# A two-layer transformer sandwich on one core: separate instruction orders for fill, steady part and drain

## The chip, the core and the metric

The kernel runs on one core of a Trainium2 chip. The core has five engines with queues of their own: PE (TensorE, matrix products), DVE (VectorE), ACT (ScalarE), POOL (GpSimd) and SP, which here only issues DMAs. Each engine takes its instructions strictly in the order in which the program lists them, and waits on semaphores that other engines count up. The metric is the device time of one execution in microseconds (us), lower is better; a result is the median of several runs.

## The reference

The input is 8 sequences of 1024 tokens with 128 channels. Four sublayers follow each other, each of the form `x = x + layernorm(f(layernorm(x)))`:

```
A: linear attention: qkv projection, rotary turn of q and k, random features
   phi = exp(W t - |t|^2/2) per head, S = sum_l phi_k v, out = (phi_q S) / (phi_q sum phi_k), output projection
B: token-shift mix with the previous token, r = sigmoid(xr Wr), k = relu(xk Wk)^2, out = r * (k Wv)
C: gated linear recurrence h_t = lam_t h_(t-1) + Bu_t over the sequence, y = H Wc + u * Dp
X: mixture of experts: 8 routed experts (top 2, softmax weights) of width 176 and a shared one of width 352,
   each silu(x wg) * (x wu) @ wd; computed densely, the routing weights multiply the hidden layer
```

## The kernel before

Tokens are cut into 16 blocks of 512 (`NB`, `TB`), two to a sequence. A block passes through the stages front (qkv of A), key (features of k and the state S), query (features of q, division, output projection), mix (B), rec (C), route (input of X and routing logits), x (the experts) and out (its norm and residual). The program is one software pipeline of 23 iterations, i = -6 to 16: in iteration i the experts work on block i, route on i+1, rec on i+2, mix on i+3, query on i+4, key on i+5, front on i+6, out on i-1 (`lags`). So iterations -6 to -1 fill the pipeline, 0 to 11 are full or nearly so, 12 to 16 drain it.

Each engine has one function `iteration(i, par)`, called for all 23, whose list of calls is the order of its instructions; `early` and `late` switch a few places for the first and last blocks. The experts' hidden layer has 1760 rows, cut into 14 chunks (`NJ`). A chunk on PE is `x_hidden_pe`: three products into a gate bank (L892 to L894) and three into an up bank (L900 to L902), and `x_down_pe`: the product with `wd` (L915) for the chunk two places earlier. Between them ACT makes silu of the gate (`sil`, L936), DVE multiplies it with the up half (`gu`, L951), and POOL multiplies that with the routing weights (L961). Chunks are numbered by their place k in the order; the last two downs of a block are issued in the next iteration (`x_tail_pe`).

There are eight PSUM banks of 128x512. Gates and ups go round in banks 1 to 3, the downs add up in bank 4, the features of k and q use banks 2, 5, 0 and 6 (`FB`), and the rest shares 0, 5, 6 and 7. Before PE overwrites a bank it waits until the engine that reads the old content is done; these waits are written out by hand at each place (`a_bank_pe` and the `after(pe, ...)` lines), as counts that follow from the lags.

Each norm is `stats` on DVE (four BN_STATS and five small operations), `root` on POOL (four small operations), then `normalise` on DVE (L212) ahead of a sublayer, or `apply` on ACT (L227) behind it, after which POOL adds the residual (L237). The expert weights are needed as the sum of two parts (`hi` in the rounded format and `lo`, the rest): DVE makes them once, during the fill (`split_w`: L1365 and L1367), from `wstage`, which is loaded twice and then serves as buffer for the chunks' products. The output of a block is written by a DMA on SP after its last residual, X's.

Of the kernel before, what the change touches and what calls it, by code (L numbers as in the profile page):

```python
# [7 lines left out]
F32 = mybir.dt.float32  # L8
# [4 lines left out]
P = 128  # L13
B, L, D = 8, 1024, 128
TB = 512
# [37 lines left out]
def build(nc, x, wqkv, wout, consts, s1c, s23, scl, wr, wk, wv, mu, wlb, bl, wc, dp, gate, wg, wu, wd, out):  # L53
    ctx = ExitStack()
    with ctx:
# [80 lines left out]

        def blocks(n):

            return min(max(n, 0), NB)
# [21 lines left out]
        def root(pool, ready, done, m, r, n, b, par, eps=LN_EPS):  # L161

            pool.wait_ge(ready, b + 1)
# [26 lines left out]
        def early(b, lag):  # L190

            return b <= lag

# [4 lines left out]
        def stats(dve, n, b, par, src, seen, done, ready=None):  # L198

            if ready is not None:  # L200
                dve.wait_ge(ready, b + 1)
# [5 lines left out]
        def normalise(dve, ph, n, b, par, dst):  # L207

            dve.wait_ge(ph.rs, 4 * b + 4)
# [6 lines left out]
        def transpose(pe, ph, b, src, bank=banks[0]):  # L216
            pe.wait_ge(ph.xn, b + 1)
            for i in range(TPB):
                ins = pe.transpose(bank[:, i * P:(i + 1) * P], src[:, i, :], ident)  # L219
            ins.then_inc(ph.tr, 1)  # L220

        def apply(act, ph, n, b, par, y, dst):

            act.wait_ge(ph.yrs, 4 * b + 4)
# [53 lines left out]
        def a_banks(b):  # L278

            if early(b, LF - 1):  # L280
                return banks[4], banks[5:7], banks[1:3], banks[3]
            return banks[0], banks[5:7], banks[5:7], banks[0]

        def a_front_pe(pe, b):
            if not early(b, LF - 1):
                after(pe, a_eq, NG * blocks(b - LF + LQ + 1))
                after(pe, a_den, blocks(b - LF + LQ + 1))
            transpose(pe, A, b, xna, a_banks(b)[0])

        def a_products_pe(pe, b, n):  # L290

            m = 2 - 2 * n
            if n == 0:
                after(pe, A.xt, b + 1)
                after(pe, b_kr, blocks(b - LF + LB + 1))
                after(pe, c_bu, blocks(b - LF + LC + 1))
                after(pe, a_rot, 4 * b)
                after(pe, x_cw, blocks(b - LF + 1))
                after(pe, a_eq, NG * blocks(b - LF + LQ + 1))
                after(pe, a_ek, NG * blocks(b - LF + LK + 1))  # L300
            elif not early(b, LF - 1):
                after(pe, a_rot, 4 * b + 2)
            else:
                after(pe, Bp.xt, blocks(b - LF + LB + 1))
                if b == 0:
                    pe.wait_ge(s_sorf_v, 3)
# [1261 lines left out]
```

## Time and profile before

| | us |
|---|---|
| median of 3 runs (1007.35 to 1008.59) | 1008.46 |
| the profiled execution | 1006.91 |
| its span, first to last instruction | 1005.1 |
| PE busy in the span | 898.3 |
| DVE, POOL, ACT busy | 749.2, 529.4, 480.5 |

The profile shows which engine was busy when, and what ended each engine's idle time. A matmul's shown duration overlaps the next one's, so that the distance between the starts of two neighbours says more of what PE takes than their durations: the six 512-column products of a chunk start 0.23 us apart, but each is shown as about 0.40 us.

### The profile page before, as it was taken

The page shows a single profiled execution, that of the slowest core. Times are in us where ns is not written, and L with a number is a line of the kernel's source. Part 1 is how long each engine was busy: PE and PEld are TensorE (multiplying, and loading weights), DVE is VectorE, ACT ScalarE, POOL GpSimd, SP SyncE. Part 2 cuts the span into 40 slices and gives each one's busy share as a digit, 9 for nine tenths or more (in the row PEclk, how much of TensorE's full clock was granted, in tenths as well). Part 3 has the DMA queues.
Part 4 walks back from the last instruction along what each step waited for, and adds up shares of the span by engine and source line. Part 5 has one row for each costly group of instructions (what it writes and reads, how often), then busy time and mean ns, then how long its engine had stood idle before and what let it go on. Part 6 is the DMA issues. An engine that isn't in the chain of part 4 may idle for free.

```text
span 1005.1 us, 20281 instructions
## 1 busy us (share of the span) xinstructions
PE 898.3 (89%) x7236; PEld 696.4 (69%) x7236; DVE 749.2 (75%) x2371; ACT 480.5 (48%) x952; POOL 529.4 (53%) x775
## 2 busy tenths in 40 slices
PE   4765765899999999999999999999999998999995
PEld 2443444587776868686886868686877777878885
DVE  3467777887988797978888787979787878675442
ACT  2233344445546454555456454555455455454342
POOL 1013243266573737375573827374565747666554
PEclk9979877799999999999999999999999999999998
DMA  8210000000000000000000000000000000000000
GB/s 240 76 37 1 1 2 0 2 1 2 11 2 9 4 2 11 2 12 1 12 2 11 2 2 11 2 12 2 11 2 12 1 11 1 12 1 12 11 12 10
DMA packets 15572, 14.28 MB, mean 14 GB/s; under 512 B 1392, under 2 KB 13168, under 8 KB 15344
## 3 DMA queue, kind: packets, MB, share of 16 engines
q1 hardware_dynamic: 15472, 12.99, 4.4%
q8 instruction: 57, 0.93, 0.4%
q14 instruction: 43, 0.35, 0.1%
HBM read 8.80 MB, written 4.19 MB: 13 GB/s over the span
## 4 chain that ended last, share of the span: by engine, by line
PE 54%; DVE 18%; ACT 12%; issue 10%; POOL 5%; DMA 0%; POOLq 0%; ACTq 0%; SPq 0%; DVEq 0%
PE bank L915 10%; PE bank L900 3%; PE bank L892 3%; PE bank L902 3%; PE bank L901 3%; PE bank L894 3%; PE bank L308 3%; PE bank L893 3%; PE bank L219 3%; PE bank L310 3%; ACT qphi L506 2%; DVE gu L951 2%; ACT sil L936 2%; PE bank L368 2%; DVE xnb L212 2%
## 5 line engine op out<-in xcount | busy, mean ns | idle before, releaser
L961 POOL TENSOR_TENSOR wstage<-gu,cw 128x512 f32<-128x512 f32 x176 | 225.2, 1283 | 83.2 <-DVE gu L951 70.3
L915 PEld LDWEIGHTS bank<-wd_sb,wstage 128*128 128x128 f32 (+1 forms) x1792 | 231.9, 192 | 27.5 <-POOL wstage L961 7.6
L915 PE MATMUL bank<-wd_sb,wstage 128*128 128x128 f32 (+1 forms) x1792 | 238.1, 277 | 5.7 <-POOL wstage L961 5.6
L936 ACT ACTIVATE sil<-bank 128x512 f32<-128x512 f32 (+1 forms) x224 | 131.3, 592 | 195.6 <-PE bank L894 194.7
L951 DVE TENSOR_TENSOR gu<-bank,sil 128x512 f32<-128x512 f32 x176 | 120.1, 688 | 136.6 <-PE bank L902 83.2
L892 PE MATMUL bank<-xh,wg_lo 128*128 128x512 f32 (+1 forms) x224 | 113.3, 506 | 2.2 <-DVE gu L951 2.2
L900 PE MATMUL bank<-xh,wu_lo 128*128 128x512 f32 (+1 forms) x224 | 90.7, 405 | 3.4 <-ACT sil L936 3.4
L164 POOL TENSOR_TENSOR nx_n<-nx_m,mhalf 128x4 f32<-128x4 f32 x16 | 3.2, 198 | 165.5 <-DVE nx_m L159 165.5
L894 PE MATMUL bank<-xh,wg_hi 128*128 128x512 f32 (+1 forms) x224 | 88.7, 396 | 0.0
L901 PE MATMUL bank<-xl,wu_hi 128*128 128x512 f32 (+1 forms) x224 | 88.6, 396 | 0.0
L893 PE MATMUL bank<-xl,wg_hi 128*128 128x512 f32 (+1 forms) x224 | 88.4, 395 | 0.0
L902 PE MATMUL bank<-xh,wu_hi 128*128 128x512 f32 (+1 forms) x224 | 88.3, 394 | 0.0
L506 ACT ACTIVATE qphi<-bank 128x512 f32<-128x512 f32 x64 | 33.1, 603 | 59.6 <-PE bank L396 59.6
L468 DVE RECIPROCAL dx<-bank 128x512 f32<-128x512 f32 x16 | 53.6, 3350 | 7.9 <-PE bank L404 7.9
L900 PEld LDWEIGHTS bank<-xh,wu_lo 128*128 128x128 f32 (+1 forms) x224 | 41.7, 186 | 22.5 <-ACT sil L936 13.6
L892 PEld LDWEIGHTS bank<-xh,wg_lo 128*128 128x128 f32 (+1 forms) x224 | 42.1, 188 | 20.4 <-issue 13.5
L902 PEld LDWEIGHTS bank<-xh,wu_hi 128*128 128x128 f32 (+1 forms) x224 | 41.6, 186 | 10.3
L894 PEld LDWEIGHTS bank<-xh,wg_hi 128*128 128x128 f32 (+1 forms) x224 | 41.7, 186 | 10.2
L901 PEld LDWEIGHTS bank<-xl,wu_hi 128*128 128x128 f32 (+1 forms) x224 | 41.7, 186 | 9.2
L951 DVE TENSOR_TENSOR wstage<-bank,sil 128x512 f32<-128x512 f32 (+1 forms) x48 | 32.7, 685 | 20.4 <-issue 19.3
L893 PEld LDWEIGHTS bank<-xl,wg_hi 128*128 128x128 f32 (+1 forms) x224 | 42.3, 189 | 5.7 <-issue 4.8
L498 ACT ACTIVATE kphi<-bank 128x512 f32<-128x512 f32 x64 | 33.0, 600 | 21.3 <-PE bank L357 21.3
(220 smaller groups left out, 1950.1 us busy)
## 6 DMA issues: line engine op xcount, KB each, us to landing
out<-xres SPq DMA_DIRECT2D x16, 256.0 KB, 2.3
cst<-consts SPq DMA_DIRECT2D x1, 1024.0 KB, 7.3
wstage<-wg SPq DMA_DIRECT2D x1, 880.0 KB, 4.7
wstage<-wu SPq DMA_DIRECT2D x1, 880.0 KB, 4.4
wd_sb<-wd SPq DMA_DIRECT2D x1, 832.0 KB, 6.9
xres<-x SPq DMA_DIRECT2D x2, 256.0 KB, 4.1
wqkv_sb<-wqkv SPq DMA_DIRECT2D x1, 320.0 KB, 4.6
cst<-consts SPq DMA_DIRECT2D x1, 102.0 KB, 2.7
```

The source lines that it names most:

```text
L468: dve.reciprocal(den[:, :], banks[0][:, :]).then_inc(a_den, 1)
L506: act.activation(qphi[:, g, :], banks[FB[g]][:, :], ACT.Exp).then_inc(a_eq, 1)
L892: pe.matmul(gate_bank(k)[0:m, :], wg_lo[:, c], xh[:, par, :], start=True, stop=False)
L893: pe.matmul(gate_bank(k)[0:m, :], wg_hi[:, c], xl[:, par, :], start=False, stop=False)
L894: pe.matmul(gate_bank(k)[0:m, :], wg_hi[:, c], xh[:, par, :], start=False, stop=True).then_inc(x_g, 1)
L900: pe.matmul(up_bank(k)[0:m, :], wu_lo[:, c], xh[:, par, :], start=True, stop=False)
L901: pe.matmul(up_bank(k)[0:m, :], wu_hi[:, c], xl[:, par, :], start=False, stop=False)
L902: pe.matmul(up_bank(k)[0:m, :], wu_hi[:, c], xh[:, par, :], start=False, stop=True).then_inc(x_u, 1)
L915: ins = pe.matmul(banks[4][:, i * P:(i + 1) * P], src[:, i * P:(i + 1) * P], wd_sb[0:m, j, :], start=(k == 0 and i == 0), stop=True, skip_ ...
L936: act.activation(sil[0:m, k % 2, :], gate_bank(k)[0:m, :], ACT.Silu).then_inc(x_sil, 1)
L951: dve.tensor_tensor(dst, up_bank(k)[0:m, :], sil[0:m, k % 2, :], ALU.mult).then_inc(x_gu, 1)
L961: pool.tensor_tensor(gc[:, k % 3, :], gu[:, j % 2, :], cw[:, par, :], ALU.mult).then_inc(x_gc, 1)
```

## The change

Nothing of what is computed changes, and every DMA stays in SP's list as it was. Each engine's `iteration` becomes three functions, `fill` (i = -6 to -1), `steady` (0 to 11) and `drain` (12 to 16), each with an order of its own:

```diff
-        def together(eng, iteration):
-            for i in range(-LF, NB + 1):
-                iteration(i, i % 2)
+        def together(eng, fill, steady, drain):
+            for i in range(-LF, 0):
+                fill(i)
+            for i in range(0, NB - LQ):
+                steady(i)
+            for i in range(NB - LQ, NB + 1):
+                drain(i)
```

PE's waits for banks are no longer written by hand: a table holds, for each bank, the semaphore and count that tell that it was read last, set where the bank is filled and asked where it is overwritten.

```diff
+        emptied = {}
+        def bank_pe(pe, k):
+            if k in emptied:
+                after(pe, emptied[k][0], emptied[k][1])
...
+            g, u = gate_bank(k), up_bank(k)
+            bank_pe(pe, g)
...
+            emptied[g] = (x_sil, n + 1)
+            bank_pe(pe, u)
...
+            emptied[u] = (x_gu, n + 1)
```

The two halves of the expert weights are made by ACT and POOL, in iterations -3 and -2, instead of DVE; the norm ahead of A moves from DVE to ACT (`normalise_act`), and one iteration ahead of its use; and the residual of X is added by POOL one iteration later (`done_b = out_b - 1`).

```diff
+        def normalise_act(act, ph, n, b, dst):
+            par = b % 2
+            act.wait_ge(ph.rs, 4 * b + 4)
+            after(act, ph.tr, b)
+            for i in range(TPB):
+                ins = act.activation(dst[:, i, :], tile(xres, b, i), ACT.Identity, scale=n.r[:, par, 1, i:i + 1],
+                                     bias=n.r[:, par, 2, i:i + 1])
+            ins.then_inc(ph.xn, 1)
...
+        def split_hi_act(act, n):
+            act.wait_ge(l_up if n else l_gate, 16)
+            act.activation((wu_hi if n else wg_hi)[:, :], wstage[:, :], ACT.Copy).then_inc(s_wsplit, 1)
+        def split_lo_pool(pool, n):
+            hi, lo = (wu_hi, wu_lo) if n else (wg_hi, wg_lo)
+            pool.wait_ge(s_wsplit, 2 * n + 1)
+            pool.tensor_tensor(lo[:, :], wstage[:, :], hi[:, :].bitcast(F32), ALU.subtract).then_inc(s_wsplit, 1)
```

On PE, at the seam between two steady iterations, before: the end of the keys' features, the two left-over downs, the transposes of `xnb`, and the state of the keys (eight rows, of which two are shown); the query's features follow these.

```order
L357 MATMUL bank<-fs,k_sq 128x128 x4
L915 MATMUL bank<-wd_sb,wstage 128x128 x8
L219 MATMUL bank<-cst,xnb 128x128 x4
L368 MATMUL bank<-kphi,vals 32x128 x4
L372 MATMUL bank<-kphi,ones 32x128 x4
```

The same place now: one down, the transposes, the query's features (`q_lin`, `q_sq`), and then the state.

```order
L346 MATMUL bank<-fs,k_sq 128x128 x4
L912 MATMUL bank<-wd_sb,wstage 128x128 x4
L236 MATMUL bank<-cst,xnb 128x128 x4
L384 MATMUL bank<-q_lin,fl 128x512 x4
L387 MATMUL bank<-q_sq,fs 128x512 x4
L358 MATMUL bank<-kphi,vals 32x128 x4
L362 MATMUL bank<-kphi,ones 32x128 x4
```

The query's features moved ahead of the state, and so closer to the keys' features, whose banks they overwrite; the second left-over down stands behind the first gate and up products now, ahead of `cexp`'s transposes.

A little later on PE, before: the first chunk's up products, the transposes of the routing weights (`cexp`), the two products of the query with the state (`sbd`), B's key product (`wk_sb`), and C's input (`wlb_sb`).

```order
L902 MATMUL bank<-xh,wu_hi 128x512
L843 MATMUL bank<-cst,cexp 128x128 x4
L404 MATMUL bank<-qphi,sbd 32x512 x4
L411 MATMUL bank<-qphi,sbd 32x512 x4
L611 MATMUL bank<-xk,wk_sb 128x512
L676 MATMUL bank<-ut,wlb_sb 32x256 x4
```

The same place now:

```order
L896 MATMUL bank<-xh,wu_hi 128x512
L912 MATMUL bank<-wd_sb,wstage 128x128 x4
L848 MATMUL bank<-cst,cexp 128x128 x4
L236 MATMUL bank<-cst,xnc 128x128 x4
L397 MATMUL bank<-qphi,sbd 32x512 x4
L402 MATMUL bank<-qphi,sbd 32x512 x4
L665 MATMUL bank<-ut,wlb_sb 32x256 x4
```

A down and the transposes of `xnc` now stand between the first chunk and the query's products, and B's key product moved behind the second chunk.

On POOL at the end of iteration -2, before: the root for B's next norm (`nb`), and then the residuals of B and C (`tmpb`, `tmpc`); the residual of A stands earlier, behind its own root.

```order
L164 TENSOR_TENSOR nb_n<-nb_m,mhalf 128x4
L165 TENSOR_SCALAR nb_r<-nb_m 128x4
L167 TENSOR_TENSOR nb_r<-nb_r,mhalf 128x4
L169 TENSOR_TENSOR nb_r<-nb_n,nb_r 128x4
L237 TENSOR_TENSOR xres<-xres,tmpb 128x512
L237 TENSOR_TENSOR xres<-xres,tmpc 128x512
```

The same place now: the residuals of A, C and B, and then that root.

```order
L256 TENSOR_TENSOR xres<-xres,tmpa 128x512
L256 TENSOR_TENSOR xres<-xres,tmpc 128x512
L256 TENSOR_TENSOR xres<-xres,tmpb 128x512
L172 TENSOR_TENSOR nb_n<-nb_m,mhalf 128x4
L173 TENSOR_SCALAR nb_r<-nb_m 128x4
L175 TENSOR_TENSOR nb_r<-nb_r,mhalf 128x4
L177 TENSOR_TENSOR nb_r<-nb_n,nb_r 128x4
```

The root, and with it DVE's norm of the next block for B, which is now the last work of DVE's fill iteration instead of the first of the next, moved behind all residuals of the iteration.

## Rows read from the trace of the kernel before

**Rows 1.** The page: PE's busy tenths and its granted clock in 40 slices of the span

```profile
PE   4765765899999999999999999999999998999995
...
PEclk9979877799999999999999999999999999999998
```

**Rows 2.** Windows by stage: stretch, length, busy (instructions) per engine, clock, DMA share, GB/s

```profile
0.00:189.82 189.82, 120.00 (x1210) 79.13 (x1210) 125.08 (x377) 64.68 (x132) 51.95 (x110) 0.83 0.16 47
189.82:750.74 560.92, 544.26 (x4524) 422.97 (x4522) 467.81 (x1474) 297.29 (x591) 329.14 (x480) 1.00 0.02 6
750.74:801.42 50.68, 47.27 (x306) 37.09 (x304) 39.01 (x129) 25.45 (x53) 30.45 (x45) 0.97 0.02 6
801.42:846.91 45.49, 42.56 (x280) 34.08 (x279) 34.32 (x97) 25.48 (x51) 28.81 (x39) 1.00 0.02 7
846.91:889.53 42.62, 40.24 (x265) 33.64 (x264) 30.15 (x111) 21.61 (x43) 27.06 (x36) 1.00 0.03 7
```

**Rows 3.** Timeline of PE in one steady iteration: start, duration, instruction, idle before

```profile
415.66 0.60 PE L843 MATMUL bank<-cst,cexp 128*128 128x128 f32 x4
416.86 1.06 PE L404 MATMUL bank<-qphi,sbd 128*32 128x512 f32 x8 [0.60 <-DVE sbd L459]
417.74 1.04 PE L411 MATMUL bank<-qphi,sbd 128*32 128x512 f32 x8
418.95 1.10 PE L611 MATMUL bank<-xk,wk_sb 128*128 128x512 f32 x2 [0.17 <-ACT cw L850]
...
422.51 0.40 PE L894 MATMUL bank<-xh,wg_hi 128*96 128x512 f32 x1
423.18 0.47 PE L900 MATMUL bank<-xh,wu_lo 128*96 128x512 f32 x1 [0.27 <-ACT sil L936]
...
457.04 1.05 PE L915 MATMUL bank<-wd_sb,wstage 128*128 128x128 f32 x8
458.27 0.50 PE L892 MATMUL bank<-xh,wg_lo 128*128 128x512 f32 x1 [0.18 <-DVE gu L951]
...
462.43 0.40 PE L357 MATMUL bank<-fs,k_sq 32*128 32x128 f32 x8
462.76 2.23 PE L915 MATMUL bank<-wd_sb,wstage 128*128 128x128 f32 x16
465.28 0.63 PE L219 MATMUL bank<-cst,xnb 128*128 128x128 f32 x4 [0.29 <-DVE xnb L212]
```

**Rows 4.** What PE waited for in the fill: total, times, longest (us)

```profile
PE bank L219 <- DVE xna L212: 20.0, 4, 11.0
PE bank L219 <- DVE xnb L212: 19.1, 4, 6.8
```

**Rows 5.** Timeline of DVE in the fill: B's norm, blocks 0, 2 and 3

```profile
65.02 1.11 DVE L212 TENSOR_SCALAR xnb<-xres,nb_r 128x128 f32<-128x128 f32 x4 [1.85 <-POOL nb_r L169]
...
135.58 3.00 DVE L212 TENSOR_SCALAR xnb<-xres,nb_r 128x128 f32<-128x128 f32 x4 [2.02 <-POOL nb_r L169]
...
179.03 2.99 DVE L212 TENSOR_SCALAR xnb<-xres,nb_r 128x128 f32<-128x128 f32 x4 [1.84 <-POOL nb_r L169]
```

**Rows 6.** Timeline of ACT at the seam of rows 3

```profile
462.97 2.06 ACT L498 ACTIVATE kphi<-bank 128x512 f32<-128x512 f32 x4 [1.56 <-PE bank L357]
```

**Rows 7.** Timeline of POOL beside the middle one of rows 5

```profile
135.49 1.26 POOL L237 TENSOR_TENSOR xres<-xres,tmpb 128x512 f32<-128x512 f32 x1
```

**Rows 8.** Timeline of DVE in iteration -1: two waits for the routing steps

```profile
165.41 0.69 DVE L762 TENSOR_TENSOR xl<-bank,xh 128x512 fp32r<-128x512 f32 x1 [1.67 <-ACT xh L757]
...
175.29 0.19 DVE L795 TENSOR_REDUCE low<-bank 128x4 f32<-128x32 f32 x1 [2.01 <-PE bank L787]
```

**Rows 9.** Groups of DVE in the fill: the first split's subtraction (count, busy, mean ns)

```profile
L1367 DVE TENSOR_TENSOR wg_lo<-wstage,wg_hi 128x1760 fp32r<-128x1760 f32 x1 | 2.0, 1993 | 0.0
```

**Rows 10.** The page's costliest group: POOL's product of a chunk

```profile
L961 POOL TENSOR_TENSOR wstage<-gu,cw 128x512 f32<-128x512 f32 x176 | 225.2, 1283 | 83.2 <-DVE gu L951 70.3
```

**Rows 11.** What PE waited for from 750.74 to 961.9

```profile
PE bank L915 <- POOL wstage L961: 5.2, 5, 1.8
```

More of the change, by code:

```diff
@@ L345, in a_keys_pe @@
         def a_keys_pe(pe, b):
-            for bank in FB:
-                a_bank_pe(pe, b - LK, bank)
+            if b == 0:
+                after(pe, s_sorf_v, 6)
             after(pe, a_cats, 2 * b + 1)
+            for g in range(NG):
+                bank_pe(pe, FB[g])
             for i in range(TPB):
@@ L382, in a_turn_pe, with a_query_pe @@
             ins.then_inc(a_turn, 1)
-        def a_query_pe(pe, b, par):
-            if not has(b - LQ + LK):
-                for bank in FB:
-                    a_bank_pe(pe, b - LQ, bank)
-            after(pe, a_ek, NG * blocks(b - LQ + LK + 1))
+            emptied[7] = (a_state, b // 2 + 1)
+        def a_query_pe(pe, b):
+            par = b % 2
             after(pe, a_cats, 2 * b + 2)
+            for g in range(NG):
+                bank_pe(pe, FB[g])
             for g in range(NG):
@@ L1088, in iteration @@
                 if has(x_b):
-                    x_chunk_pool(pool, x_b, par, 11)
-                if has(query_b) and not early(query_b, LB):
-                    root(pool, Bp.mv, Bp.rs, nb.m, nb.r, nb.n, query_b, par)
+                    x_chunk_pool(pool, x_b, 9)
+                if has(mix_b):
+                    add_residual(pool, Bp, mix_b, tmpb)
                 if has(x_b):
-                    for k in range(12, NJ):
-                        x_chunk_pool(pool, x_b, par, k)
-            together(pool, iteration)
+                    x_chunk_pool(pool, x_b, 10)
+                    x_chunk_pool(pool, x_b, 11)
+                    x_chunk_pool(pool, x_b, 12)
+                    x_chunk_pool(pool, x_b, 13)
+                if has(last_b):
+                    add_residual(pool, X, last_b, tmpx)
+            together(pool, fill, steady, drain)
         @block.scalar
@@ L1196, in iteration @@
                 if has(rec_b):
-                    apply(act, C, nyc, rec_b, par, yc, tmpc)
+                    c_front_act(act, rec_b)
                 if has(x_b):
-                    for k in range(10, NJ):
-                        x_chunk_act(act, x_b, k)
-            together(act, iteration)
+                    r_weights_act(act, x_b)
+                    x_chunk_act(act, x_b, 2)
+                if has(mix_b):
+                    b_key_act(act, mix_b)
+                if has(rec_b):
+                    c_gates_act(act, rec_b)
@@ L1206, in _ @@
+            together(act, fill, steady, drain)
         @block.tensor
@@ L1329, in _ @@
+            together(pe, fill, steady, drain)
         @block.vector
@@ L1504, in constants @@
+            together(dve, fill, steady, drain)
 def constants():
```

1043 lines of the change are left out of this document (641 added, 402 removed).

## The prediction

> **What bounds the kernel now.** I first read the page's 40 slices [rows 1]: PE is busy four to eight tenths over the first eight slices and nine tenths or more from there to the end, and its clock is below full in the first eight and full behind them but for one dip. So there are two kernels: a fill in which PE waits for others, and a pipeline in which PE is the bound. The windows [rows 2] put numbers on it. The fill ends at 189.82, where the first expert product starts; of it PE is busy 120.00, at a mean clock of 0.83. Ten full iterations follow in 560.92, which is 56.1 each, with PE idle for 16.66, 1.67 each. The next three stretches, in which front, key and query have run out, are 50.68, 45.49 and 42.62 long with 3.41, 2.93 and 2.38 of PE idle. No other engine is near its limit in the full part: DVE 467.81 of 560.92, POOL 329.14, ACT 297.29. What a new order can give there is bounded by PE's waits.
>
> Third I read one steady iteration of PE [rows 3]. Idle time understates a wait here, since a matmul's shown duration reaches about 0.16 past the point at which the next may start (0.40 shown, 0.23 between starts). So I compare distances between starts with the shown duration less 0.16. The transposes of `cexp` take 1.20 to the next start in place of 0.44: 0.76, until the query's exponentials and the masked state are there. L411 takes 1.21 for 0.88: 0.33, the key product waits for `cw`. From L894 to L900 are 0.67 for 0.23: 0.44, the third up product waits for a silu. One down takes 1.23 for 0.89: 0.34, the next gate waits for a `gu`. The two left-over downs take 2.52 for 1.78: 0.74, the last chunks' POOL products come late. That is 2.61 per iteration, and the most that waits cost there as far as these five go.
>
> One page of the Trainium skill bears on that reading: Perfetto Trace Analysis, in Identifying the Most-Contended Engine, says that PE's busy share is a poor measure of how near it is to its limit, because its instructions are pipelined. The trace agrees, by 1.67 idle against 2.61 between starts; by idle time alone the steady term below would be about 7 in place of 17.
>
> Last I read who ended PE's waits in the fill [rows 4] and DVE's norms for B there [rows 5]: `xna` and `xnb`, 39 of the fill together, 11.0 of it the start. The norms of blocks 0 and 3 start at 65.02 and 179.03: three loops in 114.0, 38 each. The fill is a loop through all engines, from one `xnb` to the next, and not any engine's work.
>
> **The steady part.** The new order takes the causes of the five waits away or gives them cover. Between the query's features and its products now stand the state, a first chunk (six starts of 0.23) and a down; the key product comes a chunk later; between the second chunk's gate and the third's up stands more than one silu; the second left-over down has more than 4 us of PE work in front of it. So I count all 2.61 as gone. Against it stands one new wait. The query's features overwrite the banks that hold the keys' features until ACT has taken the fourth exponential. At the seam the keys end at 462.76 [rows 3]; one down (0.89) and the transposes (0.44) bring PE to 464.09; the exponentials end at 462.97 + 2.06 = 465.03 [rows 6]. PE waits 0.94 there. Before, a second down and the state filled that time. Behind the waiting query stand the state and the first chunk on PE, and for them wait ACT's next exponentials and first silu. Net 2.61 - 0.94 = 1.67 an iteration, 17 for ten. Bounds: 26 if the query's wait is covered by what goes before, and 0 if DVE or POOL, in their new order, make PE wait as much elsewhere.
>
> The norm ahead of A costs ACT four instructions in place of DVE's 1.11. ACT has 297 of 561 busy, so I price it at nothing; if ACT's silu comes late by it, PE would lose at most the distance by which an up product then slips. The put-off residual of X frees POOL's middle and delays an output DMA, which has the rest of the kernel to land, except for the last; the last block's own chain is unchanged. The bank table removes waits that were long met and adds none with a work behind it: nothing. No DMA moves in SP's list, but the second load of `wstage` now waits for POOL's subtraction; its user comes an iteration later and the first expert product much later, so nothing.
>
> **The fill.** Term by term, on the loop:
> - PE's transposes of `xna` waited 9.0 in three later iterations (20.0 less the first 11.0) [rows 4], because DVE's norm stood behind the division. Done an iteration ahead by ACT, they don't wait; part of that time was also spent waiting for the division itself. I take 5 of the 9.
> - `xnb` took 3.0 in place of 1.1 in two iterations [rows 5], while POOL added residuals [rows 7]. Now POOL's root, for which DVE waits, comes behind the residuals: 2 x 1.9 = 3.8 gained. But the root then waits for two additions more in those iterations: 2 x 2 x 1.26 = 5.0 lost.
> - In iteration -1 DVE stood 1.67 and 2.01 idle ahead of the routing steps [rows 8], with other work behind it in its list; these steps are later in the new list: 3.7 gained.
> - From the end of the last `xnb` of the fill (179.03 + 2.99) to the first expert product at 189.82 are 7.8, with C's statistics, the top-2 steps and C's norm on DVE between. Now only transposes (0.63 less 0.16), the query's features (two groups like L404's and L411's, 1.8) and the state (estimated as eight groups like L357's, 0.24 each) lie there [rows 3]: 4.2. 3.5 gained.
> - The splits leave DVE: the first subtraction of 1.99 [rows 9] stood just ahead of statistics that were due; I take 1.0, and nothing for the second.
> - They enter ACT and POOL. ACT's copy of 1760 columns is, at 2.06 for four of 512 [rows 6], nearly 2.0 each, right behind the query's exponentials. In iteration -2 it delays C's gates and what follows: 2.0 lost; in -3 DVE is still dividing: nothing. POOL's subtraction is 1.283 x 1760/512 = 4.4 each [rows 10]; its roots are due later than it ends.
>
> Sum: -5 - 3.8 + 5.0 - 3.7 - 3.5 - 1.0 + 2.0 = -10. Bounds: -20 if `xna`'s 9.0 go whole and PE, less idle, keeps full clock in more of the fill than the 0.83 shows; +9 if DVE is held up for both subtractions.
>
> **The last part.** In the three short stretches PE is idle 8.7 [rows 2], and POOL's late products alone make 5.2 of what it waits behind 750 [rows 11]. The second left-over down goes behind a chunk in the two steady ones; in the drain both downs still come first, but C's transposes stand behind two chunks. I take 6, between 2 (POOL stays late) and 9.
>
> Sum: 10 + 17 + 6 = 33. The profiled execution took 1006.91, 1.5 below the median of the runs shown and 0.4 below the lowest, less than what I can price; 1006.91 - 33 = 974.
>
> **The rivals.**
> 1. All of it works, and the query's wait finds cover: fill 20, steady 26, end 9, which is 952. For it: PE has nothing else against it in the full part. Against it: the exponentials can't start before the keys' last product.
> 2. The steady gain is eaten. DVE's and POOL's lists are in order, DVE is busy 83% of the full part [rows 2], and each statistic that moves ahead of a `gu` makes the next gate wait. With 0 there, 1006.91 - 16 = 991. For it: 0.34 and 0.44 of the waits found were of this kind. Against it: a gate needs the `gu` of two chunks before, some 3 us of slack.
> 3. Slower: POOL becomes the pace. Its queue now takes the root of B's norm right ahead of chunk 11, behind statistics that DVE makes late, and the residual of X ahead of chunk 3. If chunk 11's product comes late by one root, one residual and its own length, near 4.3 (a root 1.8 from the waits in rows 5, 1.26 and 1.28), in each of the twelve iterations, steady turns from 1.67 gained to 2.6 lost: 26 and 5 lost against 12 gained in fill and drain, 1026. It decides from about 2.8 (34 over twelve) more than forecast per iteration on. Against it: POOL is busy 32.9 of 56.1 an iteration.
> 4. The subtractions on POOL hold up DVE. The row: `xnb` went from 1.11 to 3.00 while POOL added [rows 5, 7], so a DVE instruction can stand as long as POOL's next to it. If both subtractions of 4.4 fall on DVE work of the loop, 974 + 8.8 = 983.
>
> On the fourth, the Trainium skill, in SBUF — State Buffer under SBUF: two separate sides, says that the two engines share one port pair that a GpSimd instruction, or a DVE one in a two-port mode or with two SBUF inputs, takes whole, so that the other blocks until it ends. By that rule alone the fill would gain about 1 instead of 10. Rows 5 and 7 agree with it; whether the division, which reads PSUM, is held up no row here shows.
>
> **How the numbers follow.** Forecast 0.57, rivals 0.17, 0.16, 0.06 and 0.04 in their order. What a measurement of this kernel can tell from no change is about 0.2%, 2 us. The forecast's own range is 960 to 986. Rival 1 leaves 952 as its centre and rival 2 991; to leave out no more than 2 in 10 the range takes both, and some of the unknowns of the fill: 946 to 998. Faster are the forecast and rivals 1, 2 and 4: 0.94, less 0.02 for a rival 2 that also loses the fill. Same 0.02, slower 0.06.
>
> **What would show it.** Right: the first expert product near 180; ten iterations of about 54.4 between first gates; at the seam a wait of PE of about 0.9 for the `kphi` exponentials ahead of the query's features, and none ahead of the query's products, B's key product and the third up product; `xnb` at 1.1 in all blocks of the fill. Wrong: a wait of a down for POOL that repeats in each iteration (rival 3), gates that wait for `gu` (rival 2), DVE instructions of 3 us or more beside the subtractions (rival 4), or a first expert product at 190 or later.

## The result: slower, and the profile after

| | us |
|---|---|
| after, median of 4 runs (1013.89 to 1015.65) | 1014.71 |
| before, beside it, median of 4 (1007.35 to 1008.59) | 1008.03 |
| ratio, 95% interval | 1.0064 (1.0052 to 1.0076) |
| predicted | 974 (946 to 998) |
| the profiled execution after, its span | 1015.23, 1013.4 |

The change makes the kernel slower by 0.64%; the forecast was 3.3% faster. These are the windows of the changed kernel at its own boundaries of the stages, the first expert product of blocks 0, 10, 11, 12 and 13 (the columns are those of [rows 2]):

```profile
0.00:195.06 195.06, 117.25 (x1203) 75.98 (x1203) 116.08 (x362) 79.08 (x165) 61.20 (x120) 0.81 0.16 46
195.06:745.89 550.83, 538.52 (x4516) 424.00 (x4512) 480.38 (x1417) 313.39 (x627) 326.82 (x470) 1.00 0.02 5
745.89:793.90 48.01, 45.88 (x311) 36.29 (x306) 37.68 (x110) 23.81 (x48) 29.11 (x39) 1.00 0.03 7
793.90:845.78 51.88, 46.02 (x295) 36.07 (x292) 40.87 (x126) 26.36 (x52) 30.70 (x45) 0.97 0.02 6
845.78:894.32 48.54, 42.23 (x267) 34.95 (x265) 29.91 (x104) 21.59 (x43) 27.02 (x36) 0.96 0.02 6
```

Against [rows 2] the fill is 5.2 us longer, the ten full iterations are 10.1 shorter, and behind them almost everything is longer. Since the new order moves some work across the first product of a block, I take the start of the last chunk of a block (chunk 13's first gate product, `wg_lo`) as the mark where kernels are compared, and call it the last gate. Up to that of block 0 the changed kernel is 4.2 late (238.1 against 233.9); in nine periods it gains 8.3 (55.17 against 56.09 each); from block 9's to the end it loses 12.4 (278.8 against 266.4). 4.2 - 8.3 + 12.4 = 8.3, the difference of the spans.

**The fill.** What PE waited for up to its first expert product, in the order of the view (total, times, longest), with other lines left out:

```profile
PE bank L358 <- ACT kphi L497: 29.6, 5, 9.7
PE bank L236 <- ACT xna L228: 13.5, 1, 13.5
...
PE bank L236 <- DVE xnb L218: 6.6, 1, 6.6
...
PE bank L343 <- DVE ew L804: 4.5, 1, 4.5
```

The later waits for `xna`, 9.0 in [rows 4], are gone, and those for `xnb` fell from 19.1 to 6.6. In their place PE's state of the keys waits 29.6 for the keys' exponentials, which the same view of the kernel before has with 4.5. The longest of these waits is 9.66 and ends at 99.86. Why the exponentials come then stands on ACT (start, duration, instruction, idle before and who ended it):

```profile
94.09 1.65 ACT L246 ACTIVATE tmpa<-ya,nya_r 128x128 f32<-128x128 f32 x4 [5.63 <-POOL nya_r L177]
95.64 1.63 ACT L246 ACTIVATE tmpb<-yb,nyb_r 128x128 f32<-128x128 f32 x4
97.18 0.61 ACT L481 ACTIVATE q_sq<-q_lin 128x512 f32<-128x512 f32 x1
97.70 1.53 ACT L497 ACTIVATE kphi<-bank 128x512 f32<-128x512 f32 x3
```

`ya` was there at 85.02, but its statistics on DVE stand behind B's output and statistics (90.50), its root on POOL behind B's root (92.33), and the keys' exponentials behind both applies. The chain of A (statistics on DVE, root on POOL, apply on ACT) waits for the chain of B on three engines, and PE, whose list now has the state ahead of the transposes of `xnb`, waits for the end of it.

The totals alone mislead here, though. The kernel before had the exponentials behind B's apply too, and in this iteration later than now; PE's wait there had another name, since the transposes of `xnb` stood ahead of the state. Its ACT at the same place:

```profile
97.34 1.65 ACT L227 ACTIVATE tmpb<-yb,nyb_r 128x128 f32<-128x128 f32 x4 [3.27 <-POOL nyb_r L169]
98.89 2.02 ACT L498 ACTIVATE kphi<-bank 128x512 f32<-128x512 f32 x4
...
135.45 2.03 ACT L498 ACTIVATE kphi<-bank 128x512 f32<-128x512 f32 x4
```

So a good part of the 25 is an old wait under a new name (those for `xnb` lost 12.5), and what is lost shows in the next iteration. From the start of these exponentials to that of the next block's, which I call the loop's stretch below, the kernel before takes 36.6 (98.89 to 135.45), the changed one 43.2 (97.70 to 140.91):

```profile
140.91 2.01 ACT L497 ACTIVATE kphi<-bank 128x512 f32<-128x512 f32 x4
```

**The steady part.** PE at the seam that [rows 3] end with, in the changed kernel (timeline: start, duration, instruction, idle before):

```profile
460.42 0.39 PE L896 MATMUL bank<-xh,wu_hi 128*128 128x512 f32 x1
461.19 1.16 PE L912 MATMUL bank<-wd_sb,wstage 128*128 128x128 f32 x8 [0.38 <-POOL wstage L952]
...
464.28 1.16 PE L912 MATMUL bank<-wd_sb,wstage 128*128 128x128 f32 x8
465.27 0.60 PE L236 MATMUL bank<-cst,xnb 128*128 128x128 f32 x4
466.70 0.71 PE L384 MATMUL bank<-q_lin,fl 32*128 32x512 f32 x4 [0.83 <-ACT kphi L497]
```

Two waits are left in the iteration. The query's features wait 0.83 (0.99 between starts) for the exponentials, as forecast. And chunk 11's down waits 0.38 (0.54 between starts) for POOL, where the root of B's norm stands ahead of that product:

```profile
458.17 0.19 POOL L172 TENSOR_TENSOR nb_n<-nb_m,mhalf 128x4 f32<-128x4 f32 x1
...
459.69 0.20 POOL L177 TENSOR_TENSOR nb_r<-nb_n,nb_r 128x4 f32<-128x4 f32 x1
459.85 2.52 POOL L952 TENSOR_TENSOR wstage<-gu,cw 128x512 f32<-128x512 f32 x2
```

**The drain.** In iteration 12 PE stands still once for 4.50, in the middle of a chunk. PE, then ACT, then POOL around it:

```profile
873.97 0.39 PE L891 MATMUL bank<-xh,wg_hi 128*128 128x512 f32 x1
878.86 0.60 PE L894 MATMUL bank<-xh,wu_lo 128*128 128x512 f32 x1 [4.50 <-ACT sil L925]
```

```profile
869.06 0.60 ACT L925 ACTIVATE sil<-bank 128x512 f32<-128x512 f32 x1 [3.87 <-PE bank L891]
876.68 1.65 ACT L246 ACTIVATE tmpc<-yc,nyc_r 128x128 f32<-128x128 f32 x4 [7.02 <-POOL nyc_r L177]
878.23 0.57 ACT L925 ACTIVATE sil<-bank 128x512 f32<-128x512 f32 x1
```

```profile
874.92 0.20 POOL L172 TENSOR_TENSOR nyc_n<-nyc_m,mhalf 128x4 f32<-128x4 f32 x1 [7.60 <-DVE nyc_m L166]
...
876.44 0.20 POOL L177 TENSOR_TENSOR nyc_r<-nyc_n,nyc_r 128x4 f32<-128x4 f32 x1
876.59 1.26 POOL L952 TENSOR_TENSOR wstage<-gu,cw 128x512 f32<-128x512 f32 x1
```

The silu of chunk 8 stands behind C's apply, which waits for POOL's root, which waits for DVE's statistics of C, whose input PE made a chunk earlier, at 868.1. The price is more than the wait; the windows show the clock behind it (the granted clock is the third number from the end):

```profile
870.00:875.00 5.00, 4.36 (x39) 3.30 (x37) 4.63 (x21) 0.00 (x0) 0.08 (x1) 1.00 0.00 0
875.00:880.00 5.00, 1.14 (x3) 0.94 (x4) 0.69 (x1) 2.56 (x7) 4.55 (x10) 0.91 0.00 0
880.00:885.00 5.00, 4.67 (x23) 3.90 (x23) 1.48 (x4) 3.88 (x11) 2.90 (x3) 0.75 0.00 0
```

From 879.1 to 882.5 the granted clock was 0.50, half of full. From the last gate of block 11 to that of block 12 the kernel takes 50.53 in place of 43.73; PE's idle time explains 4.6 of these 6.8 (7.8 against 3.2), and 3.4 us at half clock at most 1.7 of the rest.

### The profile page after: what moved, and what is told of

Read it like the earlier page. It is cut to its first block, busy times and chain, and to the rows that moved or that the text cites. A ratio compares the mean times of both kernels' runs of the same rounds, so it can differ in the third digit from the quotient of the medians.

```text
span 1013.4 us, 20273 instructions
## 1 busy us (share of the span) xinstructions
PE 894.4 (88%) x7236; PEld 696.7 (69%) x7236; DVE 759.8 (75%) x2303; ACT 509.9 (50%) x1018; POOL 537.1 (53%) x777
## 4 chain that ended last, share of the span: by engine, by line
PE 59%; DVE 13%; POOL 11%; issue 8%; ACT 8%; DMA 1%; POOLq 0%; SPq 0%; ACTq 0%; DVEq 0%
PE bank L912 10%; PE bank L889 4%; POOL wstage L952 3%; PE bank L894 3%; PE bank L896 3%; PE bank L895 3%; PE bank L891 3%; PE bank L890 3%; PE bank L236 3%; PE bank L314 3%; PE bank L318 3%; ACT kphi L497 2%; DVE gu L940 2%; PE bank L384 2%; PE bank L703 2%
## 5 line engine op out<-in xcount | busy, mean ns | idle before, releaser
L912 PEld LDWEIGHTS bank<-wd_sb,wstage 128*128 128x128 f32 (+1 forms) x1792 | 228.2, 192 | 36.3 <-POOL wstage L952 21.1
L889 PE MATMUL bank<-xh,wg_lo 128*128 128x512 f32 (+1 forms) x224 | 118.5, 529 | 0.0
L358 PE MATMUL bank<-kphi,vals 128*32 128x128 f32 x512 | 29.5, 303 | 29.6 <-ACT kphi L497 29.6
L246 ACT ACTIVATE tmpc<-yc,nyc_r 128x128 f32<-128x128 f32 x64 | 26.4, 484 | 46.2 <-POOL nyc_r L177 46.1
L713 POOL TENSOR_TENSOR ud<-xnc,dp_sb 128x512 f32<-128x512 f32 x16 | 20.4, 1273 | 49.5 <-DVE xnc L218 49.5
L218 DVE TENSOR_SCALAR xnb<-xres,nb_r 128x128 f32<-128x128 f32 x64 | 40.7, 696 | 7.1 <-POOL nb_r L177 6.8
```

Of the source, the lines that this page charges most:

```text
L218: ins = dve.tensor_scalar(dst[:, i, :], tile(xres, b, i), n.r[:, par, 1, i:i + 1], n.r[:, par, 2, i:i + 1], ALU.mult, ALU.add)
L889: pe.matmul(banks[g][0:m, :], wg_lo[:, c], xh[:, par, :], start=True, stop=False)
L912: ins = pe.matmul(banks[4][:, i * P:(i + 1) * P], src[:, i * P:(i + 1) * P], wd_sb[0:m, j, :], start=(k == 0 and i == 0), stop=True, skip_ ...
```

## The experiments

All ratios are to the kernel before in the same batch (medians 1007.91 for e1 to e4, 1007.56 for e5 to e8, 1007.53 for e9 to e12); the changed kernel was measured only in a batch with 1008.03, so differences to its median go across batches that lie up to 0.5 apart. Single executions of one kernel lie up to 6 us apart, in step with PE's mean clock (those of e4_root_b_late are 1008.3 to 1009.2 where it was 0.957, and 1013.3 to 1014.1 at 0.951), so the table puts the stages of each profiled execution beside the medians: first expert product, last gate of block 0, mean of the nine periods behind it, and the rest to the end of the span.

| kernel | median | ratio to before (95%) | first product | block 0 done | period | rest |
|---|---|---|---|---|---|---|
| before | 1008.03 | | 189.8 | 233.9 | 56.09 | 266.4 |
| after | 1014.71 | 1.0064 (1.0052-1.0076) | 195.1 | 238.1 | 55.17 | 278.8 |
| e1_a_first | 1009.78 | 1.0020 (1.0007-1.0033) | 190.8 | 233.8 | 55.17 | 279.4 |
| e2_split_dve | 1012.58 | 1.0041 (1.0027-1.0056) | 191.3 | 234.3 | 55.12 | 279.0 |
| e3_drain_c_late | 1015.83 | 1.0070 (1.0045-1.0095) | 192.2 | 235.3 | 55.17 | 278.0 |
| e4_root_b_late | 1012.97 | 1.0037 (1.0020-1.0054) | 196.5 | 239.6 | 54.54 | 280.7 |
| e5_drain_c_chain | 1010.13 | 1.0008 (0.9991-1.0025) | 192.7 | 235.8 | 55.17 | 272.0 |
| e6_fill | 1001.58 | 0.9935 (0.9917-0.9952) | 176.7 | 226.8 | 55.12 | 278.6 |
| e7_root_down | 1005.96 | 0.9974 (0.9960-0.9989) | 197.4 | 240.4 | 54.03 | 278.6 |
| e8_all | 986.84 | 0.9793 (0.9771-0.9816) | 189.0 | 232.0 | 53.99 | 269.5 |
| e9_all_fill | 983.93 | 0.9755 (0.9733-0.9777) | 176.7 | 226.7 | 53.98 | 269.4 |
| e10_xna_dve | 982.65 | 0.9749 (0.9732-0.9766) | 172.9 | 223.0 | 54.01 | 269.4 |
| e11_x_early | 989.69 | 0.9819 (0.9803-0.9836) | 177.4 | 227.4 | 54.63 | 269.6 |
| e12_down_alone | 1005.36 | 0.9972 (0.9956-0.9989) | 196.5 | 239.6 | 54.28 | 276.2 |

The fills of after, e3, e4, e5, e7 and e12 are the same program, and their first product comes between 192.2 and 197.4; only a difference in the fill beyond that, or a wait that is plainly gone, says something. The drains of after, e1, e2, e4, e6, e7 and e12 are one program too, and take 50.5 to 51.5 in block 12 and 40.3 to 42.2 in block 13.

**The fill: A's chain first.**

```diff
 (DVE, fill)
+                    stats(dve, nya, query_b, ...)          # ahead of C's and B's output
                     c_y_dve(dve, rec_b)
                     b_gate_dve(dve, mix_b)
-                    stats(dve, nya, query_b, ...)
 (POOL: root and addition of A ahead of B's root; ACT: apply of A ahead of r_logits_act)
```

> In the fill alone, A's chain goes first again: on DVE A's output statistics ahead of C's and B's, on POOL A's root and addition ahead of B's root, on ACT the apply of A ahead of the copy of the logits. Theory 1 (the fill is longer because A's chain now queues behind C's and B's on all three engines, and the keys' exponentials behind that): the waits of the state for the keys' exponentials, 6.1, 9.7 and 9.2 us in the three middle iterations, fall by about 3 each, the first expert product comes near 186 in place of 195.1, and the time falls by about 9 to 1006. Rival (the subtractions on POOL that hold up DVE make the fill longer): the waits fall by under 1 each and the time stays within 3 of 1014.7.

The waits for the exponentials fell from 9.7 to 5.2 and from 9.2 to 7.5, the first of 6.1 stayed (no C or B stands in its way that early), and the routing scores came 1.5 earlier. First product 190.8 where 186 was forecast, median 1009.78: 4.9 less than the changed kernel's in place of 9. Direction and place are as theory 1 has it, the size is half. The applies of C and B still stand ahead of the exponentials, and the loop's stretch is 42.1 (96.50 to 138.58) against 43.2.

**The fill: the subtractions back on DVE.**

```diff
 (POOL, fill)
-                    split_lo_pool(pool, 0)   ...   split_lo_pool(pool, 1)
 (DVE, fill, ahead of c_y_dve)
+                    split_lo_pool(dve, 0)    ...   split_lo_pool(dve, 1)
```

> Both subtractions of the weights' split go back to DVE, behind the second rotation, where DVE stands idle for over 3 us; ACT keeps the copies. Theory (POOL's subtraction holds DVE for its length): the two sums for k_lin that took 3.6 and 4.2 us take 0.69 again, 6.4 us less in all; they stand on the fill's loop ahead of the division, so the first expert product comes 4 to 6 us earlier, near 190, and the time falls by as much. Rival (they were long for another reason, or what follows waits for something else anyway): the sums stay long, or the first expert product moves by under 1.5 us.

In the changed kernel, DVE beside the first subtraction, and then POOL's:

```profile
74.86 0.69 DVE L429 TENSOR_TENSOR rot<-bank,cst 128x512 f32<-128x512 f32 x1 [0.79 <-PE bank L318]
75.58 3.60 DVE L436 TENSOR_TENSOR k_lin<-rot 128x512 f32<-128x512 f32 x1
```

```profile
74.71 3.93 POOL L961 TENSOR_TENSOR wg_lo<-wstage,wg_hi 128x1760 fp32r<-128x1760 f32 x1 [4.67 <-ACT wg_hi L956]
```

The sum for `k_lin` ends 0.55 behind POOL's instruction: it stood until POOL was done. The 16 such sums of the changed kernel, and then those of this run (shortest, median, longest, in ns):

```profile
L436 DVE TENSOR_TENSOR k_lin<-rot x16: 691/693/4178, 20.3 to 709.9; 128x512 f32<-128x512 f32 x16
```

```profile
L436 DVE TENSOR_TENSOR k_lin<-rot x16: 691/692/693, 19.6 to 706.0; 128x512 f32<-128x512 f32 x16
```

The hold is gone, all 2.9 and 3.5 us of it. The first product came at 191.3, just below the earliest of the unchanged fills, and the median is 2.1 below the changed kernel's, where 4 to 6 was forecast: about a third of the 6.4 reached the end. PE's wait for the division's result (`ot_sb`) fell from 5.2 to 0.8, and its wait for `ya` behind it grew from 4.1 to 6.6; the loop's stretch is 41.1 (96.27 to 137.33) against 43.2. The mechanism of my fourth rival is shown; its price is some 2 to 3.

The Trainium skill, SBUF — State Buffer, in SBUF: two separate sides, says that a GpSimd instruction and a DVE one with two SBUF inputs lock the shared port pair against each other for the whole instruction. The trace agrees: `k_lin`, with two SBUF inputs, took 3.60 beside the subtraction, while L429, which reads one input from PSUM, ran wholly beside it in 0.69.

**The fill in a whole new order.**

```diff
 (ACT, fill: with A's apply early as in the first run)
                     a_keys_act(act, key_b)
+                    apply(act, C, nyc, route_b, yc, tmpc)   # of the iteration before
+                    apply(act, Bp, nyb, rec_b, yb, tmpb)
...
-                    apply(act, C, nyc, rec_b, yc, tmpc)
-                    apply(act, Bp, nyb, mix_b, yb, tmpb)
                     a_squares_q_act(act, front_b)
 (ACT, steady: the same two applies behind a_keys_act where i == 0)
 (DVE, fill: subtractions and A's statistics as in the two runs above; r_scores_dve ahead of c_ystats_dve;
  normalise(dve, Bp, ...) ahead of r_stats_dve and c_stats_dve)
 (POOL, fill: root and addition of A first; root(pool, Bp.mv, ...) ahead of the additions of C and B)
```

> In the fill alone: A's chain first on DVE, POOL and ACT; the subtractions of the split on DVE; ACT takes the keys' exponentials of an iteration ahead of the applies of C and B that belong to the iteration before; the routing scores ahead of C's output statistics, the norm of B ahead of the statistics of R and C, and POOL's root of B ahead of the additions of C and B. Theory 1 (the fill's loop goes through the applies to the keys' exponentials): the waits of the state for them, 6.1, 9.7 and 9.2 us, fall to about 2.5 each, the first expert product comes at about 181, and the time falls by about 13 to 1002. Rival (the loop from one xnb to the next sets the pace, as before the change, and PE only waits at another place): the waits for xnb grow by what those for the exponentials lose, and the first expert product stays at 186 or later.

PE's waits in this fill, and ACT where the block above was, now with the exponentials between the applies of A and B:

```profile
PE bank L358 <- ACT kphi L497: 17.3, 5, 6.1
...
PE bank L236 <- DVE xnb L218: 2.5, 1, 2.5
```

```profile
91.31 1.65 ACT L246 ACTIVATE tmpa<-ya,nya_r 128x128 f32<-128x128 f32 x4 [1.66 <-POOL nya_r L177]
93.38 2.02 ACT L497 ACTIVATE kphi<-bank 128x512 f32<-128x512 f32 x4
96.13 1.65 ACT L246 ACTIVATE tmpb<-yb,nyb_r 128x128 f32<-128x128 f32 x4 [0.73 <-POOL nyb_r L177]
```

The first product comes at 176.7, 18.4 earlier, more than theory 1 forecast; the waits for the exponentials are 6.1, 4.2 and 2.3 where they were 6.1, 9.7 and 9.2, and the loop's stretch is 34.8 (93.38 to 128.22). Those for `xnb` did not grow, so the rival falls. The first iteration gives 7 back: PE waits 4.0 for DVE's sum of the state (`s_all`), and the clock was 0.50 from 181.3 to 188.1. Block 0 is done at 226.8, and the median is 1001.58, as forecast. This run moves several things at once, and 12.3 less of these waits is not 18.4; how much each move gave is not shown.

**The drain: one list, and then three.**

```diff
 (ACT, drain)
-                    apply(act, C, nyc, rec_b, yc, tmpc)     # ahead of chunk 8
 ...
                     x_chunk_act(act, x_b, 10)
+                    apply(act, C, nyc, rec_b, yc, tmpc)
 (POOL, drain: add_residual of C from behind chunk 8 to behind chunk 10)
```

> In the drain alone, ACT applies C's norm behind chunk 10's silu in place of ahead of chunk 8's, and POOL adds C's residual behind chunk 10. Theory 3 (the silu of chunk 8 stands behind an apply that waits for C's output, which PE makes only a chunk earlier): PE's waits for that silu, 4.5 us in block 12 and 2.3 in block 13, go, and with them 5 to 7 us of the time: 1008 to 1010. Rival (another wait is next, for instance the apply of B or of X in the same list): under 2 us are gained.

The wait of 4.5 for the silu is gone, and the time isn't: the rest takes 278.0 against 278.8, and the median is 1015.83, 1.1 above the changed kernel's. What PE waits for behind block 9 in this run, and, in the second fence, its clock:

```profile
PE bank L912 <- POOL wstage L952: 7.2, 10, 2.8
PE bank L793 <- ACT lgt L788: 3.7, 3, 1.9
```

```profile
875.00:880.00 5.00, 3.01 (x12) 2.23 (x12) 0.00 (x0) 3.28 (x10) 2.74 (x6) 0.56 0.00 0
```

POOL's root of C stands ahead of chunk 7's product and waits for the same statistics; now that is what PE waits for. My theory as I put it falls (5 to 7 gained); the rival holds. So the next run moves the chain on all three:

```diff
 (DVE, drain: c_y_dve and c_ystats_dve from ahead of chunk 8 to behind it)
 (POOL, drain: root of C from ahead of chunk 7 to behind chunk 8, its addition behind chunk 10)
 (ACT, drain: apply of C from ahead of chunk 8 to behind chunk 9)
```

> In the drain alone, C's chain goes a chunk or more later on all three engines together: DVE's output and statistics of C behind chunk 8's gu, POOL's root of C behind chunk 8's product and its addition behind chunk 10's, ACT's apply of C behind chunk 9's silu. Theory 3a (what the drain lost is this one chain, which ran ahead of work that PE waits for on each of the three engines, so that moving it on ACT alone only handed the wait to POOL): the waits of 4.5 and 2.3 us for the silu and of 2.9 us for POOL's product are all gone, the periods of blocks 12 and 13 fall from 50.5 and 40.6 us to about 44.5 and 39, and the time falls by about 7 to 1008. Rival (PE falls back to half clock in the drain for another reason, or B's or X's apply is next in line): the period of block 12 stays above 48.

Blocks 12 and 13 take 45.44 and 38.91 in place of 50.53 and 40.60, below every drain of the old order, and the rest 272.0: 6.8 less. The median is 1010.13, 4.6 lower, where 7 was forecast. PE's longest wait from 843.5, where block 12's chunks start, to the end is 0.99, and its clock is whole where it had dropped:

```profile
875.00:880.00 5.00, 4.01 (x26) 3.50 (x26) 2.27 (x5) 3.67 (x9) 3.72 (x5) 1.00 0.01 3
880.00:885.00 5.00, 4.83 (x31) 4.09 (x29) 4.93 (x14) 2.31 (x3) 3.91 (x4) 1.00 0.00 0
```

**The steady part: the root of B, the down, and both.**

```diff
 (POOL, steady)
-                    root(pool, Bp.mv, Bp.rs, nb.m, nb.r, nb.n, query_b)
                     x_chunk_pool(pool, x_b, 11)
+                    root(pool, Bp.mv, Bp.rs, nb.m, nb.r, nb.n, query_b)
```

> In the steady part alone, POOL's root for B's norm goes behind chunk 11's product in place of ahead of it. Theory 4 (PE's wait of 0.5 us for chunk 11's product, in each iteration, comes from that root): the wait goes and the period falls from 55.17 to about 54.7, 5 us in all. Rival (the norm behind the root comes later by a product, meets chunk 12's and 13's on POOL, and makes their gu or PE's transposes of xnb late): the period stays within 0.15 of 55.17, or grows.

54.54 against 55.17 (54.7 was forecast), and PE's waits for POOL there are gone. The median is only 1.7 lower; in the profiled execution the fill came out 1.4 later and the rest 1.9 longer than in the changed kernel's, with no edit in either.

```diff
 (PE, steady)
+                    x_down_pe(pe, out_b, 13)
                     a_query_pe(pe, query_b)
                     a_state_pe(pe, key_b)
                     x_hidden_pe(pe, x_b, 0)
-                    x_down_pe(pe, out_b, 13)
```

> The changed kernel with one edit in the steady part: the second left-over down product ahead of the query's features; POOL's root stays where the change put it. Theory 4a (the wait ahead of the query's features is there because the down that covered it was moved away): the period falls by about 0.85 from 55.17 to 54.3, 8 us in all, while the wait of 0.5 for chunk 11's product stays. Rival (without the later root chunk 13's product is not there in time, the down itself waits for POOL): the period falls by under 0.4.

54.28, 0.88 less where 0.85 was forecast, and the wait for the exponentials is gone while that for chunk 11 stays. The theory holds; the median is 9.4 lower.

> In the steady part alone: POOL's root of B behind chunk 11's product, and on PE the second left-over down product ahead of the query's features in place of behind the next block's first chunk. Theory 4a (PE stands 0.99 us ahead of the query's features for the keys' exponentials, and one down of 0.89 covers it as the two downs did before the change): the period falls from 55.17 to about 53.7, that is 0.63 by the root and 0.85 by the down, 13 to 15 us in all, to about 1000. Rival (the product of chunk 13 on POOL ends too late for a down that stands there, as in the kernel before): the period stays at 54.5, with PE waiting for POOL.

Both edits together: 54.03, 1.14 less, not the 1.5 of the two gains added. Waits of 0.13 and 0.21 (between starts) that were covered come out, behind the transposes of `xnb` and ahead of those of `xnc`. The period fell short of the forecast by 0.3; the median is 1005.96, 8.8 below the changed kernel's, where 13 to 15 was forecast, with a late fill in the profiled execution (197.4).

**The residual of X.**

```diff
 (POOL, steady)
-                    add_residual(pool, X, done_b, tmpx)      # an iteration late, ahead of chunk 3
 ...
+                    add_residual(pool, X, out_b, tmpx)       # behind chunk 5
                     add_residual(pool, A, query_b, tmpa)
 (ACT, steady: apply of X from ahead of chunk 13 to ahead of a_squares_k_act)
```

> As the version with all edits, with X's last residual not put off in the steady part: ACT applies X ahead of A's squares and POOL adds it behind chunk 5, both in the iteration in which its statistics are made, as before the change. Theory (putting it off was worth nothing by itself, as priced): the period stays within 0.15 of 54.0 and the time within 2 of the version with all edits. Rival (it is what keeps POOL's middle free): PE waits for POOL's products or for a silu behind the apply, the period grows by 0.5 or more, the time by 5 or more.

The period is 54.63 against 53.98 of the version with all edits (e9_all_fill), the time 5.8 higher. In the periods of blocks 1 to 9 PE waits for one thing that it doesn't wait for there:

```profile
PE bank L793 <- ACT lgt L788: 4.9, 9, 0.7
```

The rival holds: putting the residual off is worth about 0.65 an iteration here, through the copy of the logits on ACT. That is with this placement, which is near that of the kernel before and not the same.

**All together.** First the edits of e1, e2, e5 and e7 in one kernel:

> Four edits together: A's chain first in the fill, the subtractions on DVE, root of B and second left-over down as in the steady experiment, and C's chain later in the drain on three engines. If the stages are independent and the losses are those named, the gains add: fill 5 to 8, steady 13 to 15, drain 7, from 1014.7 to 985 to 990, below both kernels. Rival (gains are given back to the clock or to another wait): 995 or more.

986.84, inside the forecast of 985 to 990: the stages add.

> The four edits run together before, with the whole of the fill's new order (the keys' exponentials ahead of the applies of C and B) in place of A's chain and the split alone. If fill and the rest are independent, the last gate product of the first block comes at about 227 in place of 232, the rest is unchanged (54.0 a period, 45.7 and 38.6 in the drain), and the time is about 981.5. Rival (the later applies of C and B make the first steady iterations late): 985 or more.

983.93 with block 0 done at 226.7, 5.3 earlier than in the version above (e6's fill in place of e1's and e2's edits), and nothing lost behind. The time is 2.4 above the forecast, between theory and rival. Last, the first norm of A on DVE:

```diff
 (ACT, fill)
-                if front_b == 0:
-                    normalise_act(act, A, na, front_b, xna)
 (DVE, fill)
                     a_stats(front_b)
+                    normalise(dve, A, na, front_b, xna)
```

> As the version with all edits, with the first block's norm of A on DVE as before the change. On ACT it took 2.9 us with a table load of 1.28, on DVE 1.1, but the table load only moves to ACT's next work, the copy of xta. Theory: the first transposes come about 1.8 earlier and xta about 0.5, and the time falls by 0.5. Rival (the whole 1.8 counts): the time falls by 1.5 or more.

982.65. The first product came 3.7 earlier in the profiled run, but the medians are 1.3 apart with intervals that overlap; whether this edit gains anything stays open. The table load of 1.28 did move to the copy `xta`: the first transposes came 1.8 earlier (10.71 against 12.50), `xta` behind them only 0.4 (13.20 against 13.62). Both versions beat both kernels, by 2.4 to 2.5% the one before.

## Why the prediction was wrong

- **The steady part**: -17 forecast; by the periods 0.92 an iteration, so 9 for ten (10 between the first products of blocks 0 and 10). The waits found were right, and so was the new one: 0.94 forecast, 0.99 measured. The step that failed is "So I count all 2.61 as gone". In their place stands 0.70 ahead of two downs: 0.54 for POOL's product of chunk 11, and 0.16 ahead of the down of another chunk, too short to be shown as idle. 2.61 - 0.99 - 0.70 = 0.92. It is the place of my third rival, the root of B ahead of chunk 11, at an eighth of the 4.3 that I gave it; the root moved by one product removes it, and 0.63 with it.
- **The query's wait** was priced well and taken as given. That it is there only because the down that covered it had moved away was in the same rows, and e12_down_alone shows the cover to be worth 0.88.
- **The put-off residual**, which has no term in my sum, is worth about 0.65 an iteration in the version with all edits. So the orders of the steady part hold gains and losses that I had both left out.
- **The fill**: -10 forecast, +5 measured. `xna` and `xnb` went as forecast or better (all four norms of the fill take 1.11 or 1.12; [rows 5] had two of 3.0), together 21 of PE's waits. The step that failed is the list of terms itself: it followed `xnb`, the loop of the kernel before, and has no term for the keys' exponentials, which ran beside it (25 more of PE's waits by name, though a good part of that was in the waits for `xnb` before). I priced the root behind the residuals, but not that statistics, root and apply of A had gone behind those of B and C. With A's chain first and the exponentials ahead of the applies of B and C (e6_fill, several moves in one), the loop's stretch takes 34.8 in place of 43.2, and the first product comes 18.4 earlier. The routing steps, 3.7 gained in my sum, gained PE nothing: it waited 4.3 for the copy of the logits and 0.5 for `ew` before, and waits 0.5 and 4.5 now. The norm ahead of A on ACT, priced at nothing, came out late at the start: PE's first wait is 13.5 in place of 11.0, and the first product of front starts at 16.16 in place of 14.14 (15.00 to 15.23 in e1, e6 and e9, 13.88 in e10, where that norm is back on DVE).
- **The subtractions**: "its roots are due later than it ends" looked at POOL's queue alone. What stood was DVE, 2.9 and 3.5, as the fourth rival has it; 0.04 was a low chance for a mechanism that [rows 5] and [rows 7] had shown; its price at the end was some 2 to 3 in place of the rival's 8.8. The same rows bore on the steady part, where the sum has no term for it: the norm for B took 1.1 there before and takes 3.0 now.
- **The last part**: -6 forecast, +12.4 measured, the largest error. The step that failed is "I take 6": I looked at the two left-over downs and at C's transposes, and not at the apply of C, which in the drain's list stands ahead of chunk 8's silu while its input comes from PE a chunk before. The chain is worth 6.8 by the profiled executions, clock included, and 4.6 by the medians. Of the rest, 2.7 lies in the periods of blocks 10 and 11 (52.25 and 52.24 against 51.29 and 50.48). From the first the steady edits take 1.3 (50.99 in e7_root_down). Of the second they show nothing: at a clock of 1.00 it took 50.83 in e7_root_down, and 50.57 and 50.67 without these edits in e1_a_first and e2_split_dve; the 52.24 was at 0.97, as was the 50.48 before. The last 2 to 3 was not tried apart.
- **The first products** at 195 and the exponentials' wait at the seam stood in the list of what would show it; by that list the fill was wrong, the seam right, and `xnb` right. The signs of rivals 3 and 4 were there too, the down that waits for POOL in each iteration and the DVE instructions of over 3 us beside the subtractions. The loss itself no rival had: rival 3 ends slower, at 1026, but by a loss in the steady part, which gained.
- **Smaller slips** in the working, none of which turns it: ACT's copies scale from [rows 6] to 1.77 and not to nearly 2.0 (they took 1.72 and 1.71, POOL's subtractions 3.93 and 3.94 for 4.4); rival 3 sets 12 gained in fill and drain where the terms give 16, which would make it 1022; and [rows 1] show a 9 for the clock in three of the first eight slices, and an 8 and a 5 for PE behind them.

## What to carry to other kernels

In lists that run strictly in order, a late instruction is paid by the work behind it on its engine: before a new order is priced, follow each chain that passes through several engines from the product that starts it, and compare its length with the place of its last piece on every list. Moving the last piece on one engine only hands the wait to the next; a chain has to move as a whole. And a wait that an order newly shows need not be a cost of what waits: at the seam it was the cover that had moved away, and in the fill an old wait under another name. When the order of a list changes, compare when the same piece of work starts, not only what the waits are put down to.

## What the runs showed of the hardware

A stop of PE can cost more than its length. Behind the 4.50 us of idle the granted clock was 0.50 from 879.1 to 882.5, and products otherwise shown as 0.40 were shown as 0.63; in e3_drain_c_late, where PE stood 2.85 and then 1.93, it was 0.50 from 875.7 to 882.4. But this differs between executions of the same orders: behind PE's stop of 2.29 in block 13 the changed kernel's clock stayed at 1.00, and behind the same stop of 2.28 in e1_a_first it was 0.51 from 916.6 to 920.0. Block 13 took 40.60 in the first and 42.19 in the second.

A DVE sum of two SBUF operands stood for 2.9 and 3.5 us beside a POOL subtraction of 3.9, and the norm for B took 3.03 beside two POOL products in each steady iteration, 2.04 when the root was moved behind the first of them, and 1.10 in the steady iterations of the kernel before:

```profile
459.93 3.03 DVE L218 TENSOR_SCALAR xnb<-xres,nb_r 128x128 f32<-128x128 f32 x4 [0.56 <-POOL nb_r L177]
```

```profile
460.10 2.04 DVE L218 TENSOR_SCALAR xnb<-xres,nb_r 128x128 f32<-128x128 f32 x4 [0.57 <-POOL nb_r L177]
```
